# Three expert layers over 24 tiles of 256 slots and 8 of 128, in place of 32 tiles of 256

## What was changed

The 32 tiles remain, but every fourth one (k % 4 == 3) has 128 slots instead of 256. So there are NC = 56 columns of 128 slots where there were 64. `columns_of(k)` says which: the 24 large tiles own columns 0 to 47, two each, and the 8 small ones columns 48 to 55. The experts' pairs are counted in units of 128: two units make a large tile, an odd one goes to a small tile.

What each engine does in a small tile: one gather instead of two, one scattered add instead of two, two transposes instead of four, `hidden` with as many instructions but 128 moving columns in place of 256, `outputs` with half of the instructions, and one of two L1553. The weights are moved whole as before, for 32 tiles. The table of rows gets 18 more DVE instructions in its chain, and 3 that stand earlier (`places`); its one-hot matrices shrink from 64 to 56 columns.

```diff
-    SLOTS, NT = 256, 32
+    SLOTS, NT, NC = 256, 32, 56
+    def columns_of(k):
+        return [48 + k // 4] if k % 4 == 3 else [6 * (k // 4) + 2 * (k % 4) + j for j in range(2)]
...
-                for j in range(2):
+                for j, c in enumerate(columns_of(k)):
                     e.indirect_dma_start(out=m.XR[i][:, j, :], out_offset=None, in_=XNT[:, :],
-                                         in_offset=bass.IndirectOffsetOnAxis(ap=m.ridi[:, 2 * k + j:2 * k + j + 1], axis=0)
+                                         in_offset=bass.IndirectOffsetOnAxis(ap=m.ridi[:, c:c + 1], axis=0)
...
-            for j in range(2):
+            for j, c in enumerate(columns_of(k)):
                 e.indirect_dma_start(out=SUM[:, :], out_offset=bass.IndirectOffsetOnAxis(
...
-                for j in range(2):
+                for j in range(len(columns_of(k))):
                     ins = e.transpose(ps[:, kk * SLOTS + j * 128:kk * SLOTS + (j + 1) * 128],
...
-            i, j3 = k % 2, k % 3
+            i, j3, n = k % 2, k % 3, 128 * len(columns_of(k))
...
-                    ins = e.matmul(ps[:, 0:SLOTS], w1[:, kk, oo * 128:(oo + 1) * 128], m.XE[i][:, kk, :],
+                    ins = e.matmul(ps[:, 0:n], w1[:, kk, oo * 128:(oo + 1) * 128], m.XE[i][:, kk, 0:n],
                                    start=(kk == 0), stop=(kk == 1))
...
-        settle(e, e.tensor_reduce(m.tl, m.CM, AX, ALU.add), "moe_v")
-        settle(e, e.memset(m.st[:, 0:1], 0.0), "moe_v")
-        settle(e, e.tensor_tensor_scan(m.st[:, 1:8], ones[:, 0:7], m.tl[:, 0:7], 0.0, ALU.mult, ALU.add), "moe_v")
...
+        e.tensor_reduce(m.units, m.CM, AX, ALU.add).then_inc(*put("moe_v"))
...
+        settle(e, e.tensor_reduce(m.pairs, m.CM[:, :, 1:T:2], AX, ALU.add), "moe_v")
+        e.tensor_tensor_scan(m.st[:, 1:9], ones[:, 0:8], m.pairs, 0.0, ALU.mult, ALU.add).then_inc(*put("moe_v"))
+        settle(e, e.scalar_tensor_tensor(out=m.odd, in0=m.pairs, scalar=-2.0, in1=m.units, op0=ALU.mult, op1=ALU.add),
+               "moe_v")
...
+        settle(e, e.tensor_tensor(small, small, m.late, ALU.add), "moe_v")
         settle(e, e.tensor_copy(m.eii, m.ei[0:P]), "moe_v", g, "experts")
...
+        settle(e, e.tensor_tensor(m.R, m.R, m.G, ALU.add), "moe_v")
```

More of the change, by code:

```diff
@@ L1229, in __init__ @@
             o += 800
-            self.cnt, self.tl, self.st, self.CM = (at(o + 8 * i, *v, p=128) for i, v in enumerate(((8,), (8,), (8,), (8, T))))
+            self.cnt, self.units, self.pairs = (at(o + 8 * i, 8, p=128) for i in range(3))
+            self.CM, self.G, t = at(o + 24, 8, T, p=128), self.TM, o - 400
+            self.st, self.os = (at(t + 16 * i, 9, p=128) for i in range(2))
+            self.odd, self.limit, self.far, self.lift, self.first, self.turn, self.late = (
+                at(t + 32 + 8 * i, 8, p=128) for i in range(7))
+            self.past2 = at(t + 96, 8, 7, p=128)
             o += 224
@@ L1240, in __init__ @@
             o += 32
-            self.rid, self.rw, self.rno = (at(o + i * 64, 64, p=128) for i in range(3))
-            self.ridi = at(o + 192, 64, p=128, dt=I32)
+            self.rid, self.rw, self.rno = (at(o + i * NC, NC, p=128) for i in range(3))
+            self.ridi = at(o + 3 * NC, NC, p=128, dt=I32)
+            self.kc = at(o + 4 * NC, NT, p=128)
             o += 256
@@ L1361, in moe_pe @@
             for n in range(h * T, (h + 1) * T):
-                ins = e.matmul(ps[:, 0:128], m.lo1[:, n, :], m.id1[:, n].rearrange("p a c -> p (a c)"), start=(n == 0),
+                ins = e.matmul(ps[:, 0:2 * NC], m.lo1[:, n, :], m.id1[:, n].rearrange("p a c -> p (a c)"), start=(n == 0),
                                stop=(n == 2 * T - 1))
@@ L1454, in moe_dve, with places @@
             settle(e, e.tensor_tensor(L, L, bcast(v, T), ALU.add), "moe_v")
+        def places():
+            k4 = m.kc.rearrange("p (a b) -> p a b", b=4)
+            e.tensor_copy(k4[:, :, 0:3], kj[:, 0:24].rearrange("p (a b) -> p a b", b=3)).then_inc(*put("moe_v"))
+            for x in range(2):
+                e.tensor_copy(m.kc.rearrange("p (a x b) -> p a x b", x=2, b=4)[:, :, x, 3], kj[:, 24:28]).then_inc(
+                    *put("moe_v"))
         if m.kind != "two":
@@ L1457, in moe_dve @@
             settle(e, e.tensor_tensor(L, L, bcast(m.mx, 8, 2), ALU.subtract), "moe_v", g, "centred")
+            places()
             e.wait_ge(*of(g, "exp"))
@@ new lines, in moe_dve @@
+        e.tensor_tensor(m.past, bcast(m.kc, 7, 2), bcast(m.st[:, 1:8], NT), ALU.is_ge).then_inc(*put("moe_v"))
+        settle(e, e.tensor_scalar(m.first[:, 0:1], m.st[:, 8:9], 2.0, 48.0, ALU.mult, ALU.max), "moe_v")
+        e.tensor_reduce(m.ei, m.past, AX, ALU.add).then_inc(*put("moe_v"))
+        settle(e, e.tensor_scalar(m.turn, kj[:, 0:8], m.first[:, 0:1], 48.0, ALU.subtract, ALU.add), "moe_v")
+        settle(e, e.tensor_tensor(m.past2, bcast(m.turn, 7, 2), bcast(m.os[:, 1:8], 8), ALU.is_ge), "moe_v")
@@ L1490, in moe_dve @@
+        settle(e, e.tensor_reduce(m.late, m.past2, AX, ALU.add), "moe_v")
+        small = m.ei.rearrange("p (a b) -> p a b", b=4)[:, :, 3]
+        settle(e, e.tensor_tensor(m.late, m.late, small, ALU.subtract), "moe_v")
+        settle(e, e.scalar_tensor_tensor(out=m.late, in0=m.turn, scalar=0.0, in1=m.late, op0=ALU.is_ge, op1=ALU.mult),
+               "moe_v")
+        settle(e, e.tensor_tensor(small, small, m.late, ALU.add), "moe_v")
         settle(e, e.tensor_copy(m.eii, m.ei[0:P]), "moe_v", g, "experts")
+        e.tensor_scalar(m.limit, m.pairs, float(SLOTS), None, ALU.mult).then_inc(*put("moe_v"))
@@ L1491, in moe_dve @@
+        e.tensor_scalar(m.far, m.os[:, 0:8], m.first[:, 0:1], 128.0, ALU.add, ALU.mult).then_inc(*put("moe_v"))
         settle(e, e.tensor_tensor(m.R, m.R, m.OF[0:P], ALU.add), "moe_v")
-        settle(e, e.scalar_tensor_tensor(out=m.R, in0=bcast(m.st[0:P], T), scalar=float(SLOTS), in1=m.R, op0=ALU.mult,
+        e.tensor_tensor(m.G, m.R, bcast(m.limit[0:P], T), ALU.is_ge).then_inc(*put("moe_v"))
+        settle(e, e.scalar_tensor_tensor(out=m.lift, in0=m.st[:, 0:8], scalar=float(SLOTS), in1=m.limit, op0=ALU.mult,
@@ L1493, in moe_dve @@
                                          op1=ALU.add), "moe_v")
+        settle(e, e.tensor_tensor(m.lift, m.far, m.lift, ALU.subtract), "moe_v")
+        e.scalar_tensor_tensor(out=m.R, in0=bcast(m.st[0:P, 0:8], T), scalar=float(SLOTS), in1=m.R, op0=ALU.mult,
+                               op1=ALU.add).then_inc(*put("moe_v"))
+        settle(e, e.tensor_tensor(m.G, m.G, bcast(m.lift[0:P], T), ALU.mult), "moe_v")
+        settle(e, e.tensor_tensor(m.R, m.R, m.G, ALU.add), "moe_v")
         for i, pick in enumerate((m.sel, m.o1)):
@@ L1549, in results @@
                 e.wait_ge(*of(g, "summed", k - 2))
-            settle(e, e.tensor_tensor(y, banks.of(g, "y", k)[:, 0:2 * D].rearrange("p (j f) -> p j f", j=2),
-                                      bcast(m.b2[k % 3], 2), ALU.add), "moe_v")
-            for j in range(2):
-                ins = e.tensor_scalar(y[:, j, :], y[:, j, :], m.rw[:, 2 * k + j:2 * k + j + 1], None, ALU.mult)
+            settle(e, e.tensor_tensor(y, banks.of(g, "y", k)[:, 0:len(c) * D].rearrange("p (j f) -> p j f", f=D),
+                                      bcast(m.b2[k % 3], len(c)), ALU.add), "moe_v")
+            for j in range(len(c)):
+                ins = e.tensor_scalar(y[:, j, :], y[:, j, :], m.rw[:, c[j]:c[j] + 1], None, ALU.mult)
             ins.then_inc(*put("moe_v", g, "y", k))
```

45 lines of the change are left out of this document (25 added, 20 removed).

## What the kernel has to compute

```
logits = xf @ gate_w + gate_b
probs = jax.nn.softmax(logits, axis=-1)
top2_vals, top2_idx = jax.lax.top_k(probs, 2)
cw = jnp.zeros((N, Ee), dtype=xf.dtype).at[jnp.arange(N)[:, None], top2_idx].add(top2_vals)
...
h = jax.nn.gelu(xf @ w1 + bb1, approximate=False)
y = h @ w2 + bb2
return (acc + we[:, None] * y, None)
```

## Where the time went without the edit

| what | value |
|---|---|
| median of 3 runs | 7203.02 us (7203.02 to 7217.07) |
| the profiled execution: span, first to last instruction | 7906.2 us |
| its mean granted clock | 0.808 |
| stage f0, first gather to last landing | 1893 to 2163 us |
| stage f1 | 3667 to 3946 us |
| stage f3, the end of the kernel | 7420 to 7893 us |
| PE busy over the span | 5426.0 us (69%) |

### Profiler output for the unedited kernel

One profiled execution on the slowest core, in us unless ns is written; L12 is line 12 of the kernel. 1 busy time (PEld: TensorE's weight loads), 2 busy tenths in 40 slices (PEclk: granted clock), 3 DMA queues, 4 the chain that ended last, 5 costly groups with the idle time before them and its releaser, 6 DMA issues.

```text
span 7906.2 us, 73457 instructions
## 1 busy us (share of the span) xinstructions
PE 5426.0 (69%) x20758; PEld 3443.5 (44%) x20758; DVE 4236.9 (54%) x12574; ACT 1138.5 (14%) x2552; POOL 3801.9 (48%) x3736
## 2 busy tenths in 40 slices
PE   4302566655876677776887776666678777777698
PEld 3102453325743333335776443454443224333587
DVE  8713676675254444445288676865533664444411
ACT  1001241111210010002242122110010001000222
POOL 3773026652556636652502666027643664666133
PEclk9998778876977875567988988788889999555799
DMA  2101243334733323334742334023334664333465
GB/s 63 39 3 30 81 134 92 92 71 127 200 93 92 91 66 91 92 74 136 187 135 83 90 88 109 9 62 89 89 72 119 184 181 126 92 92 87 130 196 173
DMA packets 345017, 801.98 MB, mean 101 GB/s; under 512 B 96963, under 2 KB 196807, under 8 KB 331845
## 3 DMA queue, kind: packets, MB, share of 16 engines
q0 software_dynamic: 202752, 491.35, 24.2%
q1 hardware_dynamic: 141872, 305.94, 12.4%
HBM read 722.42 MB, written 77.80 MB: 101 GB/s over the span
## 4 chain that ended last, share of the span: by engine, by line
PE 41%; DVE 16%; DMA 10%; issue 9%; POOL 6%; another core or an unknown queue 4%; DVEq 1%; ACT 1%; POOLq 0%; SPq 0%; PEld 0%; PEldq 0%; ACTq 0%
PE bank L2138 20%; DMA arena<-TAB,arena 6%; POOL arena L2121 5%; PE bank L1402 4%; PE bank L1388 4%; DVE arena L2182 4%; PE bank L341 3%; DVE arena L2171 2%; DVE arena L2440 1%; PE bank L1615 1%; PE bank L1604 1%; DVE arena L2161 1%; DMA SUM<-arena 1%; DVE arena L228 1%
## 5 line engine op out<-in xcount | busy, mean ns | idle before, releaser
L2138 PE MATMUL bank<-arena 128*125 128x256 f32 (+3 forms) x5824 | 2658.8, 565 | 1183.8 <-DMA arena<-TAB,arena 262.7
L2121 POOL DMA_INDIRECT arena<-TAB,arena x2080 | 1991.5, 957 | 1672.0 <-DMA TAB<-arena 652.8
L2138 PEld LDWEIGHTS bank<-arena 128*125 128x125 f32 x5824 | 1186.8, 243 | 2603.2 <-issue 921.6
L2182 DVE TENSOR_TENSOR arena<-bank,arena 125x256 f32 (+3 forms) x2912 | 1351.4, 464 | 1524.5 <-PE bank L2138 966.3
L2121 POOL DMA_INDIRECT arena<-TABa,arena x832 | 865.0, 1040 | 1162.4 <-DVEq L141 774.4
L2161 DVE TENSOR_SCALAR arena<-arena 128x125 f32<-128x125 f32 x2080 | 616.9, 297 | 275.1 <-PE bank L2138 140.6
L1739 POOL DMA_INDIRECT REC<-arena x400 | 427.8, 1070 | 230.4 <-issue 121.6
L1343 POOL DMA_INDIRECT SUM<-arena x192 | 307.4, 1601 | 459.1 <-DVE arena L1553 391.6
L341 PE MATMUL bank<-arena 128*125 128x256 f32 (+4 forms) x1600 | 455.7, 433 | 89.2 <-DVE arena L2278 24.2
L1388 PE MATMUL bank<-arena 128*128 128x256 f32 x2048 | 465.3, 383 | 7.0 <-DVE arena L1541 4.8
L1402 PE MATMUL bank<-arena 128*128 128x256 f32 x2048 | 463.9, 383 | 0.0
(11 more groups left out here) (506 smaller groups left out, 5651.6 us busy)
## 6 DMA issues: line engine op xcount, KB each, us to landing
arena<-L_ffn_pack SPq DMA_DIRECT2D x32, 2054.0 KB
arena<-L_ffn_pack SPq DMA_DIRECT2D x64, 1026.0 KB
arena<-TAB,arena POOLq DMA_INDIRECT x2080
arena<-SLR SPq DMA_DIRECT2D x52, 512.0 KB, 3.7
arena<-DLR SPq DMA_DIRECT2D x52, 512.0 KB, 4.8
arena<-TABa,arena POOLq DMA_INDIRECT x832
arena<-L_ffn_b SPq DMA_DIRECT2D x96, 128.0 KB
arena<-LROW SPq DMA_DIRECT2D x20, 610.4 KB
```

Source lines behind the costliest of these rows:

```text
L2121: e.indirect_dma_start(out=m.G[k % m.ring][:, 0:m.width], out_offset=None, in_=m.table[:, :], in_offset=bass.IndirectOffsetOnAxis(ap=eidx[ ...
L2138: e.matmul(ps[0:P, 0:m.full], m.S[k % SRING], m.G[k % m.ring], start=True, stop=True).then_inc(*put("pass_p", m.g, "summed", k))
L2182: e.tensor_tensor(o, banks.of(m.g, "added", k)[0:P, 0:m.full], o, ALU.add).then_inc(*put("pass_v", m.g, "added", k))
```

## Expected

PE was taken to bound f3, and f0 and f1 mostly, with gathers close behind. Terms of -51 (f3), -16 (f0 and f1) and +10 (tables) gave -57 us, so 7203 - 57 = 7146 us; range 7103 to 7183.

## On the chip

Faster: a run takes 0.93% less time than it did.

| what | before | after |
|---|---|---|
| median, each of 4 runs taken together | 7203.79 us (7203.02 to 7217.07) | 7135.91 us (7125.61 to 7143.16) |
| ratio, with its 95% interval | | 0.9907 (0.9892 to 0.9922) |
| span of the profiled execution | 7906.2 us | 7141.4 us |
| its mean granted clock | 0.808 | 0.820 |
| f0, f1, f3, from the first gather to the last add's issue | 266.6, 276.1, 471.2 us | 267.8, 259.8, 418.0 us |

What follows compares the result with a forecast made beforehand.

Steps and rivals of the forecast that it cites:

- PE in f3: In f3, PE work falls 7.09 us per small tile through shorter `outputs`, `hidden` and transposes, 56.7 us for eight.
- The rival in which 128 columns cost as much as 256: In all three stages, a small `hidden` is no shorter: about -20 us in all, 7183 us; chance 0.03.
- Weights late in f3: In f3, PE waits 0.55 us for weights in 14 windows around small tiles: +7.7 us, bounds 0 and 21.
- The end of f3: At the kernel's end, the last tile has one add instead of two: -2 us.
- f0 and f1: Both stages together: -32 us from less DMA work, +16 from more long waits, so -16 us; bounds -58 and +6.
- constant DMA share: In f0 and f1, engines stay as busy as before (0.74, 0.72), so dropped transfers shrink each stage by 16 us.
- six more falls of the clock: In f0 and f1, 6 more long waits, each with the clock's part of 2.6 us: +16 us.
- That PE alone bounds them: Rival for f0 and f1: PE sets their time, -58 instead of -16 us, 7104 us in all; chance 0.13.
- a long wait comes in every four tiles: Rival for f0 and f1: late gathers take the gain, +6 instead of -16 us, 7168 us; chance 0.15.
- My sign of being wrong: In f0 and f1, the forecast is wrong if transposes wait 4 us in every fourth tile or oftener.
- The slower end: Rival for f0 and f1: two long waits in every four tiles, +115 us there, 7277 us in all; chance 0.06.
- The table: Table of rows ahead of each stage: added DVE instructions cost in full, +10 us for three; bounds +7 and +13.

Runs made afterwards that it cites:

- e4: The changed kernel with the eight small tiles at the end of each stage instead of every fourth: 7125.32 us, ratio 0.9892.
- e3: The changed kernel moving only the first half of each weight row from the fourth tile on, for time alone: 7105.87 us in one run.
- e7: e4 moving only the first half of each weight row from the fourth tile on, for time alone: 7072.48 us in one run.
- e10: The changed kernel itself, run again unedited: 7148.98 us, ratio 0.9917.
- e9: e6 with odd tiles adding into a second sum, so adds wait for tile k-2's, for time alone: 7061.04 us in one run.
- e1: The changed kernel with six buffers for gathered rows instead of four in f0 and f1: 7123.13 us, ratio 0.9887.
- e6: The changed kernel with six row and three result buffers in f0 and f1, and a fourth weight buffer in all stages: 7127.84 us, ratio 0.99.

## Looking back

### Why the prediction was right, and where not

**PE in f3: right.** Foretold 7.09 us a small tile, measured 7.00 (0.112 us an instruction in `hidden`, 0.109 foretold from the earlier trace rows). The rival in which 128 columns cost as much as 256 is dead. The trace is also against the rule of the Trainium skill, "TensorE: Matmul & The Clock Gate", in its part on packing small matmuls, by which a weight load overlaps only matmuls of another row group: these loads fill all rows, and there are 32 of them in the 3.57 us of a small `hidden`.

**Weights late in f3: the mechanism right, the size too large.** I had 0.55 us in 14 windows, 7.7 us; the waits add up to 2.5. The 11.4 us from one transfer near the end of the stage was too long for most of them: that transfer landed 9.33 us after its issue (7851.65 to 7860.98), those of f3 in the changed kernel behind the start after 8.1 to 10.2, with a median of 8.9. e4, e3 and e7 show that the mechanism is this one.

**The end of f3: mis-sized.** For the last tile I had 7.09 and one add fewer, 2, together 9.1. It gave 5.7: before, from the last `hidden` (7865.00) to the end of the last add's issue (7890.9) it was 25.9, after, 20.2. The last issues of after on POOL:

```profile
7120.44 1.55 POOL L1354 DMA_INDIRECT SUM<-arena  x1 [0.30 <-issue]
...
7124.97 1.55 POOL L1354 DMA_INDIRECT SUM<-arena  x1 [2.98 <-DMA SUM<-arena]
```

The small tile's result is ready sooner, and its add waits 2.98 us for the adds before it to land: the same link as in f0, which I had not looked for here. The whole of f3 adds up: 7 small tiles at -7.00 make -49.0, transposes of the last one -0.2, the first distance from `hidden` to `hidden` -1.0 (11.18 to 10.23), waits for weights +2.5, the end -5.7, so -53.4 against -53.2 measured and -51 foretold.

**f0 and f1: the number near, by luck; the argument wrong.** Foretold -16 for both together, measured -15.1 (with e10's profile for after it is +5.3 and -14.1, -8.8 in all). I had expected the fall to follow from a constant DMA share, 0.74 and 0.72, that is, from a stage that shrinks with its DMA work, less six more falls of the clock. The falls came, seven more in place of six. But the share went down, to 0.67 and 0.71, and e9 shows 0.82: the share was never a limit, and dividing by it gave a number near the true one by luck. What happened is that loop of which I had only one sentence: gathers behind adds on POOL, adds behind the landing of adds, and gathers that land late beside the weights' transfers. As a check on f0: PE -29, longer waits of the transposes +20.8 (37.0 less 16.2), and 17 us more at half the clock +8.6, gives +0.4 against +1.2 measured. For f1, -29 + 6.8 + 1.7 = -20.5 against -16.3; the rest I can't place.

**The rivals in f0 and f1.** That PE alone bounds them did not come in this kernel; e9 shows it, once the waits are gone (222.6 and 222.4 us). That a long wait comes in every four tiles, to which I gave 0.15, is how often it came: in nearly every group one tile waited 1.7 to 4.1 us. It cost less than the 6.85 us each that I had taken: 7 distances from `hidden` to `hidden` of 9.7 to 13.0 us in f0 and 5 of 8.9 to 11.0 in f1, where PE's own is 7.35 or less, so the two stages took 15 us less together, and not 6 more. My sign of being wrong, waits of 4 us in every fourth tile, was met in how often they came and not in their length. The slower end, two long waits in every four, did not come: the second wait in a group was 0.7 to 1.1 us in most. One sum there is off: by its own terms (45, 58.6, and the 41 us of f3 and the tables) the change becomes a loss at 21 waits of 6.85 us, not at 25.

**The table: half of it.** +10 foretold, +4.9 measured (1.6, 1.9, 1.3). The step that failed is that each of the 18 instructions costs its length and the 0.03 or 0.04 behind it, as in the earlier trace rows. DVE's timeline in the table of f3, after:

```profile
6680.27 0.36 DVE L1507 TENSOR_REDUCE arena<-arena 128x8 f32<-128x200 f32 x1
6680.56 0.25 DVE L1510 TENSOR_REDUCE arena<-arena 128x8 f32<-128x96 f32 x1
6680.58 0.06 DVE L1508 MEMSET arena<- 128x1 f32 x1
6680.59 0.06 DVE L1509 MEMSET arena<- 128x1 f32 x1
6680.85 0.18 DVE L1511 TENSOR_TENSOR_SCAN arena<-arena 128x8 f32<-128x8 f32 x1
6680.94 0.15 DVE L1512 SCALAR_TENSOR_TENSOR arena<-arena 128x8 f32<-128x8 f32 x1
...
6691.89 1.61 DVE L1549 TENSOR_TENSOR arena<-arena 125x1400 bf16<-125x1400 f32 x1
6693.53 0.94 DVE L1551 TENSOR_SCALAR arena<-arena 125x1400 bf16<-125x1400 bf16 x1
```

L1507 is still running when L1510, L1508 and L1509 begin, three starts within 0.03 us. L1511 and L1512 start 0.09 apart. Where the code has no `settle` between independent instructions, the second is nearly free, and several of the new ones are of that kind: with the 1.2 us that I had for the smaller matrices, the 18 cost an estimated 2.8 us a stage, not 4.4; the diff showed it in its `then_inc` without `settle`. The one-hot matrices shrank as foretold (1.82 to 1.61, 1.05 to 0.94).

**The sum.** -57 foretold, -63 by the trace, -68 by the runs. I had carried the 57 us unscaled from a profile 703 us too long; that held, since that excess is not in the stages.

### What to carry to other kernels

Make a bound engine's work smaller, and look then at the whole loop that feeds it, link by link: each link here (late gathers, two result buffers, late weights, adds in a chain) hid another one, and one fix alone (e1) brought 27 us in one stage and cost 14 in the other, in the run that was profiled, where all together brought 45 and 37. A DMA share under 1 does not say by itself whether DMA is the limit; to find out, take the waits away and see whether the share rises. Put small tiles between large ones where a transfer of constant size has to be hidden behind each tile and PE is otherwise never idle, as in f3; where they stand best in f0 and f1 these runs do not show.

### What the runs showed of the hardware

- float32 matmuls of 128 moving columns go at 0.112 us an instruction against 0.216 for 256, with a weight load of 128x128 for each; half the columns is half the time.
- The clock fell to its lower level after an idle time of PE of 2.77 us in the window shown (0.79), and after 4.27 us in f1 before (0.57). The length of the wait alone does not decide it: in the changed kernel it fell after waits of 2.1 us (f1) and 2.3 us (f0) and not after ones of 2.5 (f1) and 2.8 (f0), and in f3 of e4 after 3.60 and 3.21 us and not after 3.02, where the window up to 7078 still has 1.00. I had counted on falls only behind waits of over 4 us.
- An add of 128 rows into HBM landed 3.6 to 9.4 us after its issue in f0 of e6, the slowest one beside a transfer of weights; where the adds of a tile have to wait for those before, four tiles take 30 to 35 us (e6). e9, where each waits for the last but one, moved 221 GB/s.
- A gather of 128 rows landed 2.8 us after its issue at the start of f0 in the changed kernel, and up to 6.6 us beside a transfer of weights.
- DVE instructions that do not wait for each other start 0.01 to 0.09 us apart, where a settled chain of the same ones goes at 0.2 us each.
